# Pair sweep of a graph layer: three engines' orders written out per batch, softmax steps moved further behind the scores

**Profiler page.** The page is one execution under the profiler, slowest core; times in us unless marked ns, Lnnn a source line. Parts: engine busy times, 40 slices in busy tenths (PEclk is TensorE's granted clock), DMA queues, the critical chain, the costliest instruction groups (busy, mean ns, idle before and its releaser), DMA issues.

```text
span 2524.2 us, 51244 instructions
## 1 busy us (share of the span) xinstructions
PE 2032.2 (81%) x15336; PEld 921.4 (37%) x15336; DVE 2349.2 (93%) x3875; ACT 2243.7 (89%) x2849; POOL 1593.8 (63%) x1464
## 2 busy tenths in 40 slices
PE   3787777777777777777777777779998999999888
PEld 2666665222222222222222222224444444444478
DVE  5999998899999999999999999988999999999867
ACT  2889997899999999999999999978888888888678
POOL 4577676999999999999999999931101011110155
PEclk8999999899999999999999999999999999999989
DMA  3011100444444444444444444479999999999632
GB/s 107 22 38 31 31 28 18 190 183 181 176 184 178 176 185 177 176 185 177 176 186 176 177 184 176 179 281 355 330 335 334 329 335 329 336 324 337 222 113 80
DMA packets 160648, 488.36 MB, mean 193 GB/s; under 512 B 19008, under 2 KB 44672, under 8 KB 160448
## 3 DMA queue, kind: packets, MB, share of 16 engines
q1 hardware_dynamic: 153296, 474.02, 50.5%
q0 software_dynamic: 4688, 12.83, 1.3%
q10 hardware_dynamic: 2592, 0.66, 0.1%
HBM read 252.32 MB, written 235.13 MB: 193 GB/s over the span
## 4 chain that ended last, share of the span: by engine, by line
ACT 36%; issue 23%; DMA 14%; PE 11%; DVE 11%; POOL 2%; ACTq 1%; DVEq 1%; SPq 0%
ACT YG L799 14%; ACT ARENA L788 13%; DMA STATS<-skew 8%; DMA skew<-HT 6%; DVE ARENA L1264 4%; ACT YG L788 3%; PE PSUM L1055 3%; ACT ARENA L805 2%; PE PSUM L1116 2%; DVE SM L1430 1%; ACT SM L850 1%; PE PSUM L1185 1%; PE PSUM L1194 1%; PE PSUM L1152 1%; POOL ARENA L627 1%
## 5 line engine op out<-in xcount | busy, mean ns | idle before, releaser
L627 POOL TENSOR_TENSOR ARENA<-HT 128x2048 f32<-128x2048 f32 x256 | 921.7, 3630 | 53.1 <-PE PSUM L1071 52.4
L1071 PE MATMUL PSUM<-ARENA,W1T 128*64 128x512 f32 x3072 | 724.9, 602 | 213.1 <-ACT YG L799 205.3
L788 ACT ACTIVATE ARENA<-ARENA 128x2048 f32<-128x2048 f32 x384 | 887.5, 2585 | 6.4 <-POOL ARENA L627 6.4
L1430 DVE BATCH_NORM_STATS2 SM<-PSUM 128x6 f32<-128x512 f32 x1024 | 646.0, 686 | 13.3 <-PE PSUM L1071 8.9
L799 ACT ACTIVATE YG<-PSUM 128x1024 f32<-128x1024 f32 x320 | 542.5, 1695 | 0.1
L1071 PEld LDWEIGHTS PSUM<-ARENA,W1T 128*64 128x64 f32 x3072 | 190.8, 136 | 741.4 <-issue 629.0
L1417 DVE TENSOR_TENSOR ARENA<-HT,PSUM 128x2048 f32<-128x2048 f32 x128 | 291.1, 2274 | 0.0
L1071 PE MATMUL PSUM<-YG,W1T 128*64 128x512 f32 x1024 | 245.6, 600 | 53.8 <-ACT YG L799 53.8
L788 ACT ACTIVATE YG<-YG 128x2048 f32<-128x2048 f32 x128 | 281.7, 2593 | 0.0
L657 POOL DMA_DIRECT2D skew<-HT x32 | 17.8, 558 | 413.5 <-ACT HT L859 413.5
L627 POOL TENSOR_TENSOR YG<-HT 128x2048 f32<-128x2048 f32 x64 | 231.9, 3624 | 0.0
(11 more groups left out here) (252 smaller groups left out, 4096.5 us busy)
## 6 DMA issues: line engine op xcount, KB each, us to landing
kept<-YG SPq DMA_DIRECT2D x416, 512.0 KB, 2.7
MN<-kept SPq DMA_DIRECT2D x224, 512.0 KB, 5.6
ARENA<-kept SPq DMA_DIRECT2D x192, 512.0 KB, 6.0
ARENA<-in_adj_dram SPq DMA_DIRECT2D x32, 256.0 KB, 2.6
STATS<-skew POOLq DMA_DIRECT2D x32, 256.0 KB, 6.6
resid<-YG SPq DMA_DIRECT2D x32, 128.0 KB, 1.7
masks<-MN SPq DMA_DIRECT2D x1, 4096.0 KB, 11.6
H<-masks SPq DMA_DIRECT2D x32, 128.0 KB, 4.7
```

The lines of the kernel that those rows point to most:

```text
L627: pool.tensor_tensor(pairs(PD[k % RING]), ahead(b, k), here(b, k), ALU.subtract).then_inc(diff_pool, 1)
L788: act.activation(PD[k % RING], PD[k % RING], ACT.Abs).then_inc(abs_a, 1)
L1071: ins = pe.matmul(lane(phase, k)[half * MID:(half + 1) * MID, c * 512:(c + 1) * 512], W1T[:, :], split[:, 2 * c:2 * c + 2, half, :], start ...
L1430: ins = dve.bn_stats(BNS[:, k * 12 + i * 6:k * 12 + i * 6 + 6], lane(phase, k)[:, i * 512:(i + 1) * 512])
```

**Starting point.**

| | before |
|---|---|
| median of three (lowest, highest) | 2528.03 us (2520.5, 2530.02) |
| the profiled execution's own time | 2525.97 us |
| its span in the profile, mean granted clock | 2524.2 us, 0.982 |
| busy over the span: PE / DVE / ACT / POOL | 81% / 93% / 89% / 63% |
| second pair sweep, roughly | from 1680 to 2375 us of the span |
| waits in 1800 to 2100 us: TensorE for DMA STATS<-skew (L1152) | 10.7 us |
| same stretch: TensorE for ACT ARENA L805 (L1055) | 15.5 us |
| same stretch: ScalarE for PE PSUM L1055 (L818) | 35.5 us + 18.2 us |
| same stretch: VectorE for ACT ARENA L818 (L1520) | 20.7 us |

**Task.**

```python
def _L2_gnn_ref(x, A_init, W1, b1, g1, be1, W2, b2, Wg, bg, gg, beg, Wt, bt):
    D = jnp.abs(x[:, :, None, :] - x[:, None, :, :])
    h = jnp.einsum('bijc,oc->bijo', D, W1) + b1            # 64 hidden channels
    m = jnp.mean(h, axis=(0, 1, 2))                         # over all pairs of all graphs
    v = jnp.mean((h - m) ** 2, axis=(0, 1, 2))
    h = _leaky((h - m) / jnp.sqrt(v + EPS) * g1 + be1)
    s = jnp.einsum('bijo,uo->biju', h, W2)[..., 0] + b2[0]
    s = jnp.where(A_init > 0, s, NEG)
    A = jax.nn.softmax(s, axis=-1)
    y = jnp.einsum('bij,bjc->bic', A, x)
    y = y @ Wg.T + bg
    ...  # batch normalisation of y, leaky, concatenation with x, @ Wt.T + bt
```

**Patch.** The second pair sweep of ScalarE, TensorE and VectorE no longer comes from a loop over steps with leads. For each engine the order within one turn is written out, and turn n holds work of up to six graphs: differences for graph n, absolute values and products for n-1, scores of n-2 (TensorE), scores out of PSUM (ScalarE) and the mask (VectorE) for n-3, the transposes of the skewed scores (TensorE), the exponential and the normalisation for n-4, product with the features and its bias for n-5. `sweep` unrolls eight turns at the start and five at the end and loops over pairs of turns between. TensorE's transposes of a graph's skewed scores (`full_b`) come at the beginning of the scores two graphs later, where they stood at step 12 of the scores one graph later; the mask addition and maximum on VectorE move with them. Step 10 is rectified by ScalarE in place of VectorE. The loads keep 13 slots; the mask load comes after a graph's 13 loads, where it stood before the last of them. GpSimd copies features (`gathered`) after the read back of the skewed scores, where it did so ahead of the writing. The work and its instructions' shapes are otherwise the same. Long runs of removed lines are left out below; they stand in the listing above.

```diff
 STATS_LAG = 3
 COPY_LAG = 3
-LOAD_SLOTS = 13
 RECT_SLOTS = 6
-RECT_ON_DVE = (0, 2, 5, 7, 10, 11)
-RECT_ON_ACT = (1, 4, 6, 12, 15)
+RECT_ON_DVE = (0, 2, 5, 7, 11)
+RECT_ON_ACT = (1, 4, 6, 10, 12, 15)
 LEAKY_KEPT = (9, 14)
 RECT_AT = tuple(sorted(RECT_ON_DVE + RECT_ON_ACT))
...
+DEPTH = 5
+MADE_BEFORE = 2
 PAIRS_AHEAD = 8
...
     with eng.Fori(0, (B - 2) // 3) as t:
         for j in range(3):
             body(t * 3 + (2 + j), (2 + j) % 3)
...
 def upto(n):
...
         copied_act = sem("copied_by_act"); copied_dve = sem("copied_by_dve"); stats_agg = sem("stats_agg"); agg_saved = sem("agg_saved")
         diff_pool = sem("diff_pool"); diff_dve = sem("diff_dve"); abs_a = sem("abs_a"); pair_a = sem("pair_a")
         stats_a = sem("stats_a")
-        slot_moved = [sem(f"slot_moved{i}") for i in range(LOAD_SLOTS)]
+        slot_moved = [sem(f"slot_moved{i}") for i in range(KEPT)]
         stored_a, back_b = slot_moved[0:STORE_SLOTS], slot_moved
         consts_b = sem("consts_b")
         diff_b = sem("diff_b"); abs_b = sem("abs_b"); pair_b = sem("pair_b")
...
             return eng.snap(value) if eng is nc.sync and not isinstance(value, int) else value
...
+        def slot(k):
+            return K[kept_index(k)]
+        def wait_loaded(eng, b, k):
+            m = kept_index(k)
+            eng.wait_ge(back_b[m], (b + (1 + B * STORE_SLOT.count(m))) * 16)
         def wait_rect_free(eng, b, k):
...
         def rect_of(k):
             return RECT[RECT_AT.index(k) % RECT_SLOTS]
...
         params = [
             (W01[:, 0:F], w_msg), (W01[:, F:2 * F], w_upd), (WL1[:, :], w_l1),
...
                 wait(sp, mask_b, known(sp, b))
                 sp.dma_start(MNB, bass.AP(masks, known(sp, b * (T * N)), [[B * T * N, P], [1, T * N]])).then_inc(mask_in, 16)
...
+            def second_pass(b):
+                start = known(sp, b * (KEPT * P * CHUNK))
+                for m, k in enumerate(KEPT_AT):
+                    if has(b - 1):
+                        sp.wait_ge(score_b, known(sp, (b - 1) * STEPS + (k + 1)))
+                    sp.dma_start(K[m], bass.AP(kept, start + m * P * CHUNK, [[CHUNK, P], [1, CHUNK]])).then_inc(back_b[m], 16)
+                if has(b - 1):
+                    load_mask(b - 1)
+            second_pass(0)
+            with sp.Fori(1, B) as b:
+                second_pass(b)
             load_mask(B - 1)
             sp.wait_ge(score_b, B * STEPS)
             sp.wait_ge(u_in, 16 * B)
...
                 pool.affine_select(out=fold, in_=fold, compare_op=ALU.not_equal, fill=1.0,
                                    base=off, pattern=[[-1, P]], channel_multiplier=1).then_inc(const_made, 1)
...
+            for q in range(MADE_BEFORE):
+                pool.wait_ge(pair_a, 2 * ((B - 1) * STEPS + STEPS - RING + q + 1))
+                pool.tensor_tensor(pairs(MD[q]), ahead(0, MADE_AT[q]), here(0, MADE_AT[q]), ALU.subtract).then_inc(diff_b, 1)
             inverse_root(small[:, 12:13], small[:, 11:12], 1)
...
             pool.wait_ge(zeroed, 1)
             pool.dma_start(skew[:, :, :].rearrange("t p j -> p t j"), U[:, :, :]).then_inc(skewed, 16)
             for b in range(B):
-                if b > 0:
-                    gathered(b - 1)
                 pool.wait_ge(s_out, b + 1)
                 pool.wait_ge(skewed, b * 32 + 16)
                 pool.dma_start(bass.AP(skew, 1, [[N + 1, P], [1, HALF]]), SS[:, 0:HALF]).then_inc(skewed, 16)
...
                 wait(pool, own_b, b)
                 pool.dma_start(U[:, :, :], skew[:, :, :].rearrange("t p j -> p t j")).then_inc(u_in, 16)
+                if b > 0:
+                    gathered(b - 1)
             gathered(B - 1)
             inverse_root(MV[:, 2:3], MV[:, 1:2], 2)
             for b in range(B):
...
                     act.activation(OUTGOING[STORE_SLOT[m]], lane(phase, k), ACT.Copy).then_inc(copied_act, 1)
             triples(act, first_pass)
-            def magnitude(b, u, q):
+            def magnitude(b, q):
                 act.wait_ge(diff_b, b * MADE + q + 1)
                 act.activation(MD[q], MD[q], ACT.Abs).then_inc(abs_b, 1)
             for k in range(STEPS - COPY_LAG, STEPS):
                 if k == STEPS - 1:
-                    magnitude(0, 0, 0)
+                    magnitude(0, 0)
                 take_out(B - 1, (B - 1) % LANES, k)
             act.wait_ge(consts_b, 1)
...
                     act.wait_ge(score_b, (b - 1) * STEPS + MADE_AT[q] + 1)
                 act.activation(MADE_OUT[q], PW[(u + q) % 2], ACT.Identity, bias=SHIFT1, scale=SCALE1).then_inc(affine_made, 1)
...
+            def affine(b, k):
+                wait_loaded(act, b, k)
+                act.activation(slot(k), slot(k), ACT.Identity, bias=SHIFT1, scale=SCALE1).then_inc(affine_kept, 1)
+            def rectified(b, *steps):
+                for k in steps:
+                    wait_loaded(act, b, k)
+                    wait_rect_free(act, b, k)
+                    act.activation(rect_of(k), slot(k), ACT.Relu, bias=SHIFTA).then_inc(rect_act, 1)
+            def second_pass(n, u):
+                w = 1 - u
+                if has(n - 3):
+                    rectified(n - 3, 12)
+                    affine(n - 3, 14)
+                if has(n - 2):
+                    from_made(n - 2, u, 1)
+                if has(n - 1) and not (isinstance(n, int) and n == 1):
+                    magnitude(n - 1, 0)
+                if has(n - 3):
+                    rectified(n - 3, 15)
+                if has(n - 2):
+                    rectified(n - 2, 1)
+                    from_made(n - 2, u, 2)
+                if has(n - 1):
+                    magnitude(n - 1, 1)
+                if has(n - 3):
+                    b = n - 3
+                    act.wait_ge(score_b, (b + 1) * STEPS)
+                    if has(b - 1):
+                        act.wait_ge(skewed, b * 32 + 16)
+                    act.activation(SS[:, :], SCORE[w], ACT.Identity, bias=C0).then_inc(s_out, 1)
+                if has(n - 2):
+                    rectified(n - 2, 4)
+                if has(n - 1):
+                    magnitude(n - 1, 2)
+                if has(n - 2):
+                    affine(n - 2, 9)
+                    rectified(n - 2, 6, 10)
+                if has(n - 1):
+                    from_made(n - 1, w, 0)
+                if has(n - 5):
+                    act.wait_ge(yg_b, n - 4)
+                    act.activation(xr(n - 5), PS[1][:, 0:N], ACT.Identity, bias=BG).then_inc(ygs_b, 1)
+                if has(n - 4):
+                    act.wait_ge(max_b, n - 3)
                     for t in range(T):
                         ins = act.activation(SM[:, 0, t * N:(t + 1) * N], SM[:, 0, t * N:(t + 1) * N], ACT.Exp,
                                              bias=mx[:, 0, t:t + 1], accum_out=rs[:, 0, t:t + 1])
                     ins.then_inc(exp_b, 1)
...
+            sweep(act, DEPTH, second_pass)
             act.wait_ge(bn_y, 1)
...
                     terms = [(W2P, MADE_OUT[q])]
                 elif k in LEAKY_KEPT:
                     pe.wait_ge(leaky_kept, b * len(LEAKY_KEPT) + LEAKY_KEPT.index(k) + 1)
-                    terms = [(W2P, K[slot_of(u, k)])]
+                    terms = [(W2P, slot(k))]
                 else:
                     if k in RECT_ON_DVE:
                         pe.wait_ge(rect_dve, b * len(RECT_ON_DVE) + RECT_ON_DVE.index(k) + 1)
                     else:
                         pe.wait_ge(rect_act, b * len(RECT_ON_ACT) + RECT_ON_ACT.index(k) + 1)
-                    terms = [(WLIN, K[slot_of(u, k)]), (WREL, rect_of(k))]
+                    terms = [(WLIN, slot(k)), (WREL, rect_of(k))]
                 if k == 0:
                     wait(pe, s_out, b - 1)
                 for i, (weights, moving) in enumerate(terms):
...
                                         stop=k == STEPS - 1 and i == len(terms) - 1)
                 ins.then_inc(score_b, 1)
...
+            def second_pass(n, u):
+                w = 1 - u
+                def scores(*steps):
+                    if has(n - 2):
+                        for k in steps:
+                            score_matmuls(n - 2, u, k)
+                if has(n - 4):
+                    b = n - 4
+                    pe.wait_ge(u_in, (b + 1) * 16)
+                    wait(pe, mask_b, b)
+                    for i, other in enumerate((U[:, 0, 0:P], U[:, 1, P:N], U[:, 0, P:N], U[:, 1, 0:P])):
+                        ins = pe.transpose(PS[0][:, i * P:(i + 1) * P], other, ident[:, :])
+                    ins.then_inc(full_b, 1)
+                scores(0, 1, 2, 3)
+                if has(n - 5):
+                    pe.wait_ge(trc_b, n - 4)
+                    pe.wait_ge(hw_b, n - 4)
+                    for jt in range(T):
+                        ins = pe.matmul(PS[1][:, 0:N], H[:, 0, jt, :], PT[:, 0, jt * N:(jt + 1) * N],
+                                        start=jt == 0, stop=jt == T - 1)
+                    ins.then_inc(yg_b, 1)
```

(128 more changed lines are left out.)

**Outcome.** Faster: a run takes 2.2% less time than it did.

| | before | after |
|---|---|---|
| median of four executions (lowest, highest) | 2526.91 us (2520.5, 2530.02) | 2469.75 us (2466.49, 2472.37) |
| ratio, 95% interval | | 0.9782 [0.9768, 0.9797] |
| span in the profile, granted clock | 2524.2 us, 0.982 | 2464.4 us, 0.985 |

What follows compares the result with a forecast made beforehand. The prediction took a loop of waits of 22.21 us per graph as the bound, TensorE next: 1.5 us off each of 31 graphs is 46 us, less 6 us at the ends, 40 us off 2528: 2488 us, range 2470 to 2508.

Steps and rivals of the forecast that it cites:

- a loop of waits of 22.21 us: Second pair sweep: scores' exit from PSUM, skewed write 5.04 us, read back 6.95 us, TensorE's transposes, next exit; the change opens it.
- the next bound: Second pair sweep: TensorE stays at 20.0 us per graph and bounds the kernel once the loop of waits opens.
- what is left of small waits: Second pair sweep: with small waits left, a graph takes 20.7 us for 22.2; 1.5 us times 31 graphs is 46 us.
- the ends: Start and end of the second sweep: the deeper pipeline gives back about 6 us there.
- The range's lower edge: Whole kernel: 2470 us if TensorE ran without any gap.
- the transposes' new place: TensorE's transposes at the start of the scores two graphs on, some 5 us later, open the loop and give slack.
- The waits of neighbours: In 300 us, TensorE's waits for an absolute value (15.5 us) and ScalarE's for a fresh product (53.7 us) should mostly go.
- The moved rectification: One rectification takes 0.75 us from VectorE, gives ScalarE 1.14 us; VectorE comes to 19.4 us, ScalarE to 19.1 us.
- The transfers: Second sweep's DMA: share 0.91 at 329 GB/s, queues have moved 414, so close to a bound, not one; otherwise 2508 us.

**Why the prediction was right, and where steps of it missed.**

**The main cause.** The prediction put the gain down to a loop of waits of 22.21 us that the change opens, and that held. In the kernel before, a graph of the second sweep took 22.21 us in the stretch looked at (22.10 us on the mean of the middle 27 of 31 periods) since a loop of waits closed over it: its scores left PSUM on ScalarE, were written skewed (5.04 us) and read back (6.95 us), TensorE waited for them at step 12 of the next graph, and its product after that held up ScalarE, which let the next scores out late: in the trace 4.06 us after TensorE's last step. After the change the exit comes 0.47 us after that step, the trip has slack, TensorE has no wait left and a graph takes the 20.32 us of TensorE's own work. The 31 periods between the first and the last exit shrank from 680.2 to 619.0 us in the profiles, where the whole span shrank by 59.8 us; between the medians, 2526.91 and 2469.75 us, it is 57 us. With nothing but the transposes and the softmax three steps later in the old order the kernel took 2487.51 us, 37 us less than the 2524.92 us beside it.

**Where the bound went.** The prediction named TensorE as the next bound, at 20.0 us. The bound was right: with one of its 27 terms per graph left out, the period of the kernel after fell from 20.32 to 19.88 us, the term's own 0.44 us, and the kernel took 2455.11 us, 14.6 us less. The size was 0.3 us short: 19.96 us was the busy time of 22 us, and the whole period of 22.21 us (1900 to 1922.21 us) has 20.17 us. The Trainium skill (Perfetto Trace Analysis, Identifying the Most-Contended Engine) warns that TensorE's busy share is a poor measure of closeness to its peak, as its instructions are pipelined. No run here measures the distance to the peak; the weight loads of this TensorE were at 46% where its busy share was 100%, and the shortened kernel shows that as a sign of the bound in this order the share was good.

**The steps that failed: what is left of small waits, and the ends.** The forecast put 0.7 us of waits on TensorE's 20.0 us, so 20.7 us per graph and 1.5 us off each; there were no waits and 20.32 us, and each of the middle 27 periods lost 1.78 us, 7.7 us more in all than forecast. The larger miss is the ends. At 1.5 us for each of the four outer periods (the first two and the last two of 31), less 6 us for the deeper pipeline, the forecast put them at nothing. They gave 11.6 us: the outer four periods lost 13.0 us, the deeper start cost 3.8 us, and what follows the last exit was 2.4 us shorter. Why the outer periods lost more than the middle ones no run shows. Together that is 19 us beyond the forecast's 40 us, in the profiles; between the medians it is 17 us. The range's lower edge was mis-summed too: TensorE without any gap, said to give 2470 us, comes to 2528 - 31 x 2.2 + 6 = 2466 us by the prediction's own terms. That 2469.75 us fell on that edge is in part luck: its work was larger and the ends cheaper than the sum had them.

**Which part opened the loop.** The prediction gave it to the transposes' new place. That is sufficient together with the later softmax in the old order, as the 2487.51 us show, though the exit there still came 3.1 us late. It is not needed in the new order: with the transposes put back behind step 12, the kernel after took 2470.75 us. There the exit is prompt and the read back lands near 1926.8 us, 4.1 us before the transposes begin. The later place with a late exit was not run in the new order.

**The waits of neighbours.** The prediction said that TensorE's wait for an absolute value and ScalarE's for a product just made should mostly go, and counted nothing for them. They are a bound of their own. With only the exit moved ahead in the old order the transfers left the chain, but the kernel took 2514.71 us, 10 us less: TensorE's product, a rectification, the exit, the exponential and the absolute value on ScalarE, and the next graph's product closed a second loop at 21.70 us. With the softmax three steps later and step 10 on ScalarE, a loop of the same kind through another absolute value closed at 20.60 us (2479.29 us). In the kernel before, the absolute value in the chain ended as its product began. In the written orders the absolute values end 1.5, 5.2 and 5.7 us ahead of their products, the affines begin 5 us or more behind them, and no such loop is left. That is the last 0.28 us per graph, some 8 us. That it is these leads, and not GpSimd's changed order or the mask's load, is read from the traces; no run changed them by themselves.

**The moved rectification.** Moving the rectification of step 10 from VectorE to ScalarE was to bring VectorE to 19.4 us; with it VectorE has 19.6 us of 20.32 us. In the written orders it is worth nothing that can be measured: with step 10 on VectorE again 2471.14 us, VectorE 99.5% busy. In the old order with the later softmax, where VectorE had 20.23 us of 20.92 us and TensorE's weight loads waited for it, the same move gave 8.2 us (2487.51 to 2479.29 us; 6.2 us, if each is taken against the kernel before timed beside it). Lead, not only load, decides what such a move is worth.

**The transfers.** The prediction took them as close to a bound at a DMA share of 0.91, but not as one, and that held. In the kernel after the share was 0.98 at 361 GB/s; one term less on TensorE still went through to the time, and 371 GB/s were moved. The Trainium skill (Perfetto Trace Analysis, Identifying the Most-Contended Engine) says to judge DMA by HBM utilization, the bytes moved per second over the memory's peak, and not by the occupancy of the 16 engines, which misleads; the traces agree, as the next section but one shows with its numbers.

**What to carry to other kernels.**

When every engine shows some idle time in each period, follow the chain from one repetition of an instruction to the next: its length is the period, and the loop that it closes, here an exit from PSUM standing behind other work in ScalarE's order, is what to open. Expect a second loop close behind the first; look for it in the waits between neighbours before pricing the gain, since opening the first alone gave 10 us here and opening all gave 57. Once the loops were open with some slack, the period here fell to the busiest engine's own work with no residue of waits. Price the first and last few periods apart from the middle: here they gave 12 of the 60 us.

**What the runs showed of the hardware.**

A DMA share near 1 did not mark a ceiling here: it was 0.94 at 355 GB/s in the kernel before with its softmax later and step 10 on ScalarE, 0.91 at 329 GB/s in the kernel before as it was, 0.98 at 361 GB/s after, and 1.03 at 414 GB/s at the start of the sweep. The skewed write and read back did not suffer from the higher share: the read back's median to landing was 6.0 us after and 6.6 us before, that of the two writes 4.1 and 4.6 us after, 4.8 and 5.3 us before.

GpSimd's copy of 128x256 elements takes 0.50 us or over three times that, by what VectorE is doing when it begins. Timelines of GpSimd in the kernel before, and in the kernel after:

```profile
1917.75 0.50 POOL L648 COPY H<-XR 128x256 f32<-128x256 f32 x1 [2.35 <-PE PSUM L1142]
```

```profile
1918.95 1.68 POOL L612 COPY H<-XR 128x256 f32<-128x256 f32 x1
```

In the second, VectorE has a subtraction of 128x2048 under way from 1918.09 to 1920.38 us, and the copy ends just behind it, at 1920.63 us; the rectification that follows on VectorE then takes 0.89 us and not 0.75 us. In the first, the subtraction ended at 1917.98 us and the copy at 1918.25 us. All eight traces agree. Of the 239 such copies from 1700 to 2330 us, 228 ended 0.24 to 0.27 us behind the end of a subtraction, leaky or rectification of VectorE, whether they took 0.44 or 3.13 us; in the other eleven no such instruction of VectorE ended under the copy, and they took 0.40 to 0.41 us. So the copy in effect waits the instruction of VectorE out. GpSimd's recorded spans are rough, but these times repeat. It cost nothing here, as neither engine was the bound.
